# New orders of the same steps on five engines, and 66 scheduled warm-up matmuls in place of 138

**Profile.** The page is one execution under the profiler, slowest core; times in us unless marked ns, Lnnn a source line. Parts: engine busy times, 40 slices in busy tenths (PEclk is TensorE's granted clock), DMA queues, the critical chain, the costliest instruction groups (busy, mean ns, idle before and its releaser), DMA issues.

```text
span 298.8 us, 4891 instructions; the slowest of 8 cores (290.3 to 298.8 us)
## 1 busy us (share of the span) xinstructions
PE 233.1 (78%) x1593; PEld 156.9 (53%) x1607; DVE 188.8 (63%) x885; ACT 118.1 (40%) x257; POOL 62.5 (21%) x87
## 2 busy tenths in 40 slices
PE   0059769187988588699998999998789987989971
PEld 0054434044953344459887988684457664544530
DVE  3999599863239747734255379444954499789322
ACT  1007544025440541664115312547068123566731
POOL 8600100112032000200003400045111132244521
PEclk9999979665799867959999999999689999587999
DMA  4679820000451000200010400022000505000011
GB/s 90 149 267 283 252 87 2 1 0 2 153 210 62 1 2 1 94 15 0 2 35 33 180 0 4 0 109 105 0 4 15 200 2 212 2 2 3 0 37 35
DMA packets 10751, 19.82 MB, mean 66 GB/s; under 512 B 2208, under 2 KB 4324, under 8 KB 10214
## 3 DMA queue, kind: packets, MB, share of 16 engines
q1 hardware_dynamic: 10726, 19.51, 19.8%
HBM read 9.45 MB, written 0.52 MB: 33 GB/s over the span
## 4 chain that ended last, share of the span: by engine, by line
PE 55%; DVE 23%; ACT 6%; issue 6%; POOL 5%; DMA 3%; SPq 1%; ACTq 0%; POOLq 0%; DVEq 0%
PE bank L1400 9%; PE bank L1443 8%; PE bank L1265 7%; DVE rowmax L672 6%; PE bank L1383 4%; PE bank L1457 4%; PE bank L1423 4%; PE bank L1365 4%; PE bank L1238 3%; ACT work L1122 3%; DMA cvec<-in_cond_64t 2%; PE bank L1272 2%; DVE raw L530 2%; DVE raw L536 2%; DVE raw L538 2%
## 5 line engine op out<-in xcount | busy, mean ns | idle before, releaser
L1122 ACT ACTIVATE work<-bank 128x512 f32<-128x512 f32 x84 | 43.6, 609 | 30.2 <-PE bank L1383 30.0
L672 DVE TENSOR_REDUCE rowmax<-bank 128x2 f32<-128x512 f32 x64 | 39.9, 672 | 9.6 <-PE bank L1365 9.4
L1238 PE MATMUL bank<-big_k,ident_bf 128*128 128x512 bf16 x92 | 27.5, 410 | 11.6 <-DVE rowmax L672 5.1
L1400 PE MATMUL bank<-work,vp 128*32 128x256 f32 x384 | 31.6, 484 | 1.5 <-ACT work L1145 1.2
L1365 PE MATMUL bank<-ks,qs 63*128 63x256 f32 x192 | 23.6, 342 | 5.1 <-ACT work L1122 3.2
L1383 PE MATMUL bank<-qs,ks 64*128 64x256 f32 x192 | 22.8, 336 | 5.2 <-DVE rowmax L672 1.7
L1365 PEld LDWEIGHTS bank<-ks,qs 63*128 63x128 f32 x192 | 15.8, 207 | 17.0 <-issue 8.4
L1383 PEld LDWEIGHTS bank<-qs,ks 64*128 64x128 f32 x192 | 15.1, 201 | 16.8 <-issue 11.0
L669 DVE CUSTOM_DVE_ANT_0 c1t<-bank,big_q 128x256 bf16<-128x256 f32 x64 | 22.8, 419 | 0.0
L1400 PEld LDWEIGHTS bank<-work,vp 128*32 128x32 f32 x384 | 13.6, 133 | 14.1 <-issue 9.5
L1238 PEld LDWEIGHTS bank<-big_k,ident_bf 128*128 128x128 bf16 x103 | 8.9, 101 | 23.1 <-DVE rowmax L672 5.9
(11 more groups left out here) (248 smaller groups left out, 487.2 us busy)
## 6 DMA issues: line engine op xcount, KB each, us to landing
qs<-parts SPq DMA_DIRECT2D x18, 256.0 KB, 2.5
ks<-parts SPq DMA_DIRECT2D x18, 256.0 KB, 2.5
staged_in<-in_w_in SPq DMA_DIRECT2D x2, 768.0 KB, 5.5
parts<-in_w_gate SPq DMA_DIRECT2D x1, 1024.0 KB, 11.9
parts<-in_w_hid SPq DMA_DIRECT2D x1, 1024.0 KB, 14.6
w_down<-in_w_down SPq DMA_DIRECT2D x1, 1024.0 KB, 15.3
staged_in<-in_w_in SPq DMA_DIRECT2D x1, 1024.0 KB, 7.0
w_out<-in_w_out SPq DMA_DIRECT2D x3, 256.0 KB, 14.3
```

The costliest lines, as they stand in the source:

```text
L672: a = dve.tensor_reduce(tops.rearrange("p (t a) -> p t a", a=1), bank[:, :].rearrange("p (t s) -> p t s", t=TC), AX, ALU.max)
L1122: act.activation(tile, scores, ACT.Exp, scale=HD ** -0.5).then_inc(L.probs.of(b), 1)
L1238: pe.matmul(bank[:, :], ident_bf[:], big_k[:, :, :].rearrange("p c s -> p (c s)"), start=True, stop=True)
L1400: m = pe.matmul(pv_bank[HW * i:HW * (i + 1), (k % 2) * S:(k % 2 + 1) * S], of.vp[:, c, DC * (j % HALF) + j // HALF, :], probs_tile(n, b, j ...
```

**Timings so far.**

| | before |
|---|---|
| time, median of 2 runs | 300.27 us (296.3 and 304.25) |
| the profiled execution's own time | 300.95 us |
| its span, slowest core (core 2) | 298.8 us |
| spans of the cores | 290.3 to 298.8 us |
| mean granted TensorE clock of the cores | 0.895 (core 2) to 0.934 |
| TensorE matmul busy | 233.1 us (78%), 1593 instructions |
| VectorE / ScalarE / GpSimd busy | 188.8 / 118.1 / 62.5 us |
| chain that ended last, TensorE matmuls | 55% of the span |
| chain that ended last, VectorE | 23% |
| chain that ended last, ScalarE / issue / GpSimd / DMA | 6% / 6% / 5% / 3% |

**Task.**

```python
def reference(x, cond, ...):       # x (16, 256, 256), 16 heads of 16
    x = x + L0(x, cond)            # low-rank map through an orthogonalized 64x64 matrix
    x = x + L1(x, cond)            # rmsnorm, attention, Wo, rmsnorm, swiglu (hidden 1024)
    x = x + L2(x, cond)            # attention, coherence gate tanh(x Wc1) Wc2, field term, Wout
    x = x + L3(x, mask, cond)      # masked attention, Wo, rmsnorm, modulation from cond
    return x

def attention(x, Wq, Wk, Wv, Wo):  # the part that L1, L2 and L3 share
    q, k, v = heads(x @ Wq.T), heads(x @ Wk.T), heads(x @ Wv.T)
    p = softmax(einsum('bhld,bhmd->bhlm', q, k) / 4)
    return merge(einsum('bhlm,bmhd->bhld', p, v)) @ Wo.T
```

**Change tried.** It reorders the steps in all five lists and gives other counts in `FILL`: 66 matmuls in 14 places for 138 in 36. `pv` calls `fill` only at an even step, so the entries at `pv` 1 and 3, 44 matmuls in either version, issue nothing: 94 are issued before and 22 after. `v` and `coh1` on TensorE get explicit waits for the transposed activations and the split weights, since `k` no longer always stands ahead of `v` or `coh1`, which relied on its waits. No matmul, activation or transfer of the computation itself is added or removed. The lists of VectorE, ScalarE, GpSimd and SyncE, left out here, follow the new TensorE list. Among the differences: `2.0:v` and `2.0:coh1` leave the place between `2.0:q` and `2.0:k`, `2.1:v` and `2.1:coh1` that between `2.1:q` and `2.1:k`, `1.1:v` follows `1.1:k`, and `3.0:wo` stands beside `3.1:wo` at the end.

```diff
--- before.py
+++ after.py
@@ -44,53 +44,52 @@
 
 ORDER = {
     "tensor": """
-        1.0:ortho 1.0:rank 1.0:cond 1.0:turn 1.1:mix 1.1:cond 1.0:xT 1.1:xT 1.0:q 1.0:k 1.0:v 1.1:q 1.1:v 1.1:k 1.0:smax:0-15
-        1.1:smax:0-1 1.0:probs:0-7 1.1:smax:2-5 1.0:probs:8-9 1.0:pv:0-1 1.0:probs:10-15 1.1:smax:6-9 1.0:pv:2-3 1.1:smax:10-15
-        1.1:probs:0-1 1.0:wo 1.1:probs:2-9 1.0:yT 1.1:pv:0-1 1.1:probs:10-13 1.0:ffn:0-1 1.1:probs:14-15 1.0:ffn:2-7 1.1:pv:2-3
-        1.0:down:0-5 1.1:wo 1.0:down:6-7 2.0:xT 1.1:yT 2.0:q 2.0:v 2.0:coh1 2.0:k 2.0:coh2 1.1:ffn:0 2.0:sumv 1.1:ffn:1 1.1:down:0
-        1.1:ffn:2-3 2.0:smax:0-3 1.1:down:1-3 2.0:smax:4-9 1.1:ffn:4-5 2.0:smax:10-11 1.1:ffn:6-7 1.1:down:4 2.0:probs:0-3 1.1:down:5
-        2.0:probs:4-7 2.0:smax:12-13 1.1:down:6-7 2.0:pv:0 2.1:xT 2.0:pv:1 2.0:smax:14-15 2.1:q 2.1:v 2.1:coh1 2.1:k 2.0:probs:8-9
-        2.1:coh2 2.1:sumv 2.0:probs:10-15 2.1:smax:0-3 2.0:pv:2-3 2.1:smax:4-13 2.0:wo 2.1:smax:14-15 2.1:probs:0-7 3.0:xT 3.0:mod
-        2.1:probs:8-9 2.1:pv:0-1 2.1:probs:10-15 3.0:q 3.0:k 2.1:pv:2-3 3.0:v 2.1:wo 3.0:smax:0-3 3.1:mod 3.0:smax:4-7 3.1:xT
-        3.0:smax:8-9 3.1:q 3.1:k 3.1:v 3.0:smax:10-15 3.0:probs:0-7 3.1:smax:0-7 3.0:pv:0-1 3.0:probs:8-11 3.1:smax:8-9 3.0:probs:12-15
-        3.1:smax:10-13 3.1:probs:0-1 3.1:smax:14-15 3.0:pv:2-3 3.1:probs:2-7 3.0:wo 3.1:probs:8-9 3.1:pv:0-1 3.1:probs:10-15 3.1:pv:2-3
-        3.1:wo""",
+        1.0:ortho 1.0:rank 1.0:cond 1.0:turn 1.1:mix 1.0:xT 1.1:cond 1.0:q 1.0:k 1.1:xT 1.0:v 1.1:q 1.1:k 1.0:smax:0-13 1.1:v
+        1.0:probs:0-1 1.0:smax:14-15 1.0:probs:2-5 1.1:smax:0-1 1.0:probs:6-7 1.1:smax:2-7 1.0:pv:0 1.0:probs:8-9 1.0:pv:1
+        1.0:probs:10-13 1.1:smax:8-9 1.0:probs:14-15 1.1:smax:10-15 1.0:pv:2-3 1.1:probs:0-7 1.0:wo 1.1:probs:8-11 1.1:pv:0-1 1.0:yT
+        1.1:probs:12-15 1.1:pv:2 1.0:ffn:0-2 1.1:pv:3 1.0:ffn:3-4 1.0:down:0-2 1.1:wo 1.0:ffn:5-7 1.0:down:3-7 2.0:xT 1.1:yT 2.0:q
+        2.0:k 1.1:ffn:0-3 1.1:down:0-1 2.0:smax:0-1 1.1:down:2 2.0:smax:2-7 1.1:ffn:4-5 1.1:down:3 2.0:smax:8-9 1.1:ffn:6-7
+        2.0:smax:10-13 1.1:down:4-7 2.0:probs:0-3 2.0:smax:14-15 2.1:xT 2.0:v 2.1:q 2.1:k 2.0:coh1 2.0:probs:4-7 2.0:coh2
+        2.0:probs:8-11 2.0:pv:0-1 2.0:probs:12-13 2.1:smax:0-1 2.0:probs:14-15 2.0:sumv 2.1:smax:2-7 2.0:pv:2-3 2.1:coh1 2.1:v
+        2.1:smax:8-13 2.1:coh2 2.0:wo 2.1:probs:0-1 2.1:smax:14-15 2.1:sumv 2.1:probs:2-7 3.0:xT 2.1:pv:0-1 2.1:probs:8-11 3.0:q
+        2.1:probs:12-15 3.0:k 2.1:pv:2-3 3.0:smax:0-1 3.0:v 3.0:smax:2-5 2.1:wo 3.0:smax:6-9 3.1:mod 3.0:smax:10-11 3.1:xT 3.0:mod
+        3.1:q 3.1:k 3.0:probs:0-1 3.0:smax:12-13 3.0:probs:2-3 3.0:smax:14-15 3.1:v 3.0:probs:4-7 3.1:smax:0-3 3.0:pv:0-1
+        3.0:probs:8-9 3.1:smax:4-7 3.0:probs:10-13 3.1:smax:8-11 3.0:probs:14-15 3.1:smax:12-15 3.1:probs:0-3 3.0:pv:2 3.1:probs:4-5
+        3.0:pv:3 3.1:probs:6-11 3.1:pv:0 3.1:probs:12-13 3.1:pv:1 3.1:probs:14-15 3.1:pv:2-3 3.0:wo 3.1:wo""",
     "vector": """
...
 
 
 
 FILL = {
-    (1, 'probs', 0, 1): 4, (1, 'probs', 4, 0): 3, (1, 'probs', 8, 1): 4, (1, 'pv', 1, 1): 12, (1, 'pv', 2, 0): 1, (1, 'pv', 3, 0):
-    6, (1, 'q', 0, 0): 1, (1, 'smax', 0, 0): 6, (1, 'smax', 0, 1): 2, (1, 'smax', 4, 0): 8, (1, 'smax', 6, 0): 1, (1, 'smax', 8, 0):
-    2, (1, 'smax', 10, 0): 2, (1, 'smax', 12, 0): 2, (1, 'smax', 14, 0): 3, (1, 'wo', 0, 0): 1, (1, 'xT', 0, 1): 2, (2, 'probs', 8,
-    0): 8, (2, 'probs', 8, 1): 4, (2, 'pv', 1, 0): 6, (2, 'pv', 1, 1): 4, (2, 'pv', 3, 1): 14, (2, 'q', 0, 0): 1, (2, 'smax', 0, 1):
-    3, (2, 'smax', 10, 1): 2, (2, 'smax', 12, 1): 2, (2, 'wo', 0, 1): 8, (2, 'xT', 0, 0): 4, (3, 'probs', 0, 0): 1, (3, 'probs', 2,
-    0): 2, (3, 'pv', 1, 1): 2, (3, 'pv', 2, 1): 7, (3, 'q', 0, 1): 2, (3, 'smax', 6, 0): 1, (3, 'smax', 8, 1): 1, (3, 'wo', 0, 1): 6}
+    (1, 'probs', 2, 1): 1, (1, 'probs', 10, 0): 1, (1, 'pv', 1, 1): 12, (1, 'pv', 3, 0): 6, (1, 'smax', 6, 0): 1, (1, 'smax', 8, 0):
+    11, (2, 'pv', 1, 0): 6, (2, 'pv', 1, 1): 4, (2, 'pv', 3, 1): 14, (2, 'xT', 0, 0): 2, (3, 'probs', 14, 0): 2, (3, 'pv', 1, 1): 2,
+    (3, 'smax', 0, 0): 2, (3, 'smax', 6, 1): 2}
 
 ONCE = ("turn", "ortho", "top", "shares")
 FI = 0.3 * 0.7
@@ -1339,9 +1338,14 @@
                     if what == "v":
 
                         bank = head.wait_free(pe, n, b, "v")
+                        pe.wait_ge(*L.xt.at(b, 2))
+                        if n > 1:
+                            pe.wait_ge(s_lo, later_split[n, "w_in"])
                         in_parts(of, x_lo[n].at(b, 1), lambda part, *rest: tokens_first(bank, w_in[part][:, 2], *rest)).then_inc(head.sem, 1)
                     if what == "coh1":
                         bank = head.wait_free(pe, n, b, "coh1")
+                        pe.wait_ge(*L.xt.at(b, 2))
+                        pe.wait_ge(s_lo, later_split[n, "w_in"])
                         in_parts(of, x_lo[n].at(b, 1), lambda part, *rest: outputs_first(bank, w_in[part][:, 3], *rest)).then_inc(head.sem, 1)
                     if what == "coh2":
```

More of the change, by code:

```diff
@@ L55 @@
-        3.0:smax:8-9 3.1:q 3.1:k 3.1:v 3.0:smax:10-15 3.0:probs:0-7 3.1:smax:0-7 3.0:pv:0-1 3.0:probs:8-11 3.1:smax:8-9 3.0:probs:12-15
-        3.1:smax:10-13 3.1:probs:0-1 3.1:smax:14-15 3.0:pv:2-3 3.1:probs:2-7 3.0:wo 3.1:probs:8-9 3.1:pv:0-1 3.1:probs:10-15 3.1:pv:2-3
-        3.1:wo""",
-    "vector": """
[L59 to L68, removed]
@@ L69 @@
-    "scalar": """
[L70 to L76, removed]
+        1.0:ortho 1.0:rank 1.0:cond 1.0:turn 1.1:mix 1.0:xT 1.1:cond 1.0:q 1.0:k 1.1:xT 1.0:v 1.1:q 1.1:k 1.0:smax:0-13 1.1:v
@@ new lines @@
+        3.1:q 3.1:k 3.0:probs:0-1 3.0:smax:12-13 3.0:probs:2-3 3.0:smax:14-15 3.1:v 3.0:probs:4-7 3.1:smax:0-3 3.0:pv:0-1
+        3.0:probs:8-9 3.1:smax:4-7 3.0:probs:10-13 3.1:smax:8-11 3.0:probs:14-15 3.1:smax:12-15 3.1:probs:0-3 3.0:pv:2 3.1:probs:4-5
+        3.0:pv:3 3.1:probs:6-11 3.1:pv:0 3.1:probs:12-13 3.1:pv:1 3.1:probs:14-15 3.1:pv:2-3 3.0:wo 3.1:wo""",
+    "vector": """
+        1.0:top 1.0:ortho 1.0:shares 1.0:cond 1.0:xn 1.1:cond 1.0:xT 1.1:xn 1.0:q 1.0:k 1.1:xT 1.1:q 1.1:k 1.0:smax:0-7 1.0:neg:0
+        1.0:smax:8-15 1.0:neg:1 1.1:smax:0-7 1.0:pv:1 1.1:neg:0 1.0:rz:0 1.0:norm:0 1.1:smax:8-15 1.1:neg:1 1.0:pv:3 1.0:rz:1
+        1.0:norm:1 1.0:oT 1.0:wo 1.0:yn 1.1:pv:1 1.0:yT 1.1:pv:3 1.1:rz:0-1 1.0:ffn:0-2 1.1:norm:0-1 1.1:oT 1.1:wo 1.0:ffn:3 1.1:yn
+        1.0:ffn:4-7 1.0:down:7 2.0:xT 1.1:yT 2.0:q 2.0:k 1.1:ffn:0-3 2.0:smax:0-7 1.1:ffn:4-5 2.0:smax:8-9 1.1:ffn:6 2.0:neg:0
+        1.1:ffn:7 2.0:smax:10-13 1.1:down:7 2.1:xT 2.0:smax:14-15 2.0:neg:1 2.1:q 2.1:k 2.0:coh3 2.0:pv:1 2.1:smax:0-1 2.0:rz:0
+        2.1:smax:2-6 2.0:pv:3 2.0:norm:0 2.0:rz:1 2.1:smax:7 2.0:norm:1 2.1:neg:0 2.1:smax:8-9 2.0:oT 2.1:smax:10-15 2.1:neg:1
+        3.0:xT 2.1:coh3 2.1:pv:1 3.0:q 2.1:rz:0 2.1:norm:0 3.0:k 2.1:pv:3 2.1:rz:1 2.1:norm:1 3.0:smax:0-1 2.1:oT 3.0:smax:2-7
+        3.0:neg:0 3.1:xT 3.0:smax:8-10 3.1:q 3.0:smax:11 3.1:k 3.0:smax:12-15 3.0:neg:1 3.1:smax:0-3 3.0:pv:1 3.1:smax:4-7 3.1:neg:0
+        3.1:smax:8-15 3.1:neg:1 3.0:pv:3 3.0:rz:0-1 3.0:norm:0-1 3.1:pv:1 3.0:oT 3.1:rz:0 3.1:norm:0 3.1:pv:3 3.1:rz:1 3.1:norm:1
+        3.1:oT 3.0:resid 3.1:resid""",
@@ new lines @@
+    "scalar": """
+        1.0:top 1.0:rank 1.0:squares 1.0:turn 1.1:mix 1.0:xT 1.1:squares 1.0:q 1.0:k 1.1:xT 1.0:v 1.1:q 1.1:k 1.1:v 1.0:probs:0-15
+        1.1:probs:0-10 1.0:wo 1.1:probs:11 1.0:yT 1.1:probs:12-15 1.0:ffn:0 2.0:split 1.0:ffn:1-2 1.1:wo 1.0:ffn:3-7 2.0:xT 1.1:yT
+        2.0:q 2.0:k 1.1:ffn:0-7 2.0:probs:0-3 2.1:xT 2.0:v 2.1:q 2.1:k 2.0:coh1 2.0:probs:4-7 2.0:coh2 2.0:probs:8-15 2.0:sumv
+        2.1:coh1 2.1:v 2.1:coh2 3.0:split 2.0:wo 2.1:probs:0-1 2.1:sumv 2.1:probs:2-7 3.0:xT 2.1:probs:8-11 3.0:q 2.1:probs:12-14
+        3.0:k 2.1:probs:15 3.0:v 2.1:wo 3.1:xT 3.1:mod 3.1:q 3.1:k 3.0:probs:0 3.0:mod 3.0:probs:1-2 3.0:expo:0 3.0:probs:3
+        3.0:expo:1 3.1:v 3.0:expo:2 3.0:probs:4-13 3.0:expo:8-9 3.0:probs:14-15 3.0:expo:10 3.1:probs:0-1 3.1:expo:0 3.1:probs:2-4
+        3.1:expo:1-2 3.1:probs:5-13 3.1:expo:8-10 3.1:probs:14-15 3.0:squares 3.1:squares""",
@@ L77 @@
     "gpsimd": """
-        1.0:squares 1.1:squares 2.0:split 1.0:yn 1.1:yn 2.0:v 2.0:vsum 2.0:field 2.1:v 2.1:vsum 3.0:split 2.1:field 2.0:norm:1 2.0:wo
-        3.0:mod 2.1:norm:1 2.1:wo 3.1:mod 3.0:cap:0-2 3.0:cap:8-10 3.1:cap:0-2 3.0:squares 3.1:cap:8-10 3.0:resid 3.1:squares""",
+        1.0:squares 1.1:squares 1.0:yn 2.0:split 1.1:yn 2.0:v 2.0:vsum 2.0:field 2.0:norm:1 2.1:v 2.1:vsum 2.0:wo 2.1:field
+        3.0:split 2.1:norm:1 2.1:wo 3.0:cap:0-2 3.1:mod 3.0:cap:8-10 3.1:cap:0-2 3.0:mod 3.1:cap:8-10 3.0:squares 3.1:squares
@@ L80 @@
+        3.0:resid""",
     "sync": """
-        1.0:stack:0-1 1.1:stack:0-1 1.0:max:0-1 1.1:max:0-1 3.0:load 2.0:stack:0-1 2.0:max:0-1 2.1:stack:0-1 2.1:max:0-1 3.0:stack:0-1
-        3.0:max:0 3.1:stack:0-1 3.0:max:1 3.1:max:0-1 3.0:resid 3.1:resid""",
+        1.0:stack:0-1 1.1:stack:0-1 1.0:max:0-1 1.1:max:0-1 3.0:load 2.0:stack:0-1 2.0:max:0-1 2.1:stack:0-1 2.1:max:0-1
```

(2 more changed lines are left out.)

**Forecast.** It took TensorE, with handoffs to VectorE's row maxima and ScalarE's exponentials, as most often on the chain that ended last. Sum: 300.3 - 3 (fills) - 4 (order) + 3.4 (clock) = 296.7 us, range 286 to 304.

**Outcome.** Faster: a run takes 6.7% less time than it did.

| | before | after |
|---|---|---|
| time, median | 301.35 us (10 runs, 296.3 to 304.25) | 278.36 us (11 runs, 276.54 to 280.62) |
| ratio after / before | | 0.9326, 95% interval 0.9277 to 0.9375 |
| spans of the cores in the profiled execution | 290.3 to 298.8 us | 265.9 to 276.2 us |
| mean granted clock of the cores | 0.895 to 0.934 | 0.905 to 0.931 |

The kernel is faster by 6.7%.

The account below looks back on a forecast made before the run.

Parts of the forecast that it names:

- Fills: TensorE's filling matmuls: 94 issued become 22; on the chain they hold up 4.7 us at most, counted as 3 us gained.
- Order: Layer 2, `v` and `coh1` behind `k`: scores begin 2.8 us sooner, layer 1's batch 1 gains 1.4; of 7 us, 4 counted.
- The clock: Where TensorE now pauses, the clock may stay at half: two `pv` blocks slip at 1.7 us each, 3.4 us lost.
- The way to the slower side: Thinned fills leave layers 2 and 3 at low clock: eight blocks cost 13.6 us, about 307 us; slower by over 2%: 0.20.

**Why the prediction was wrong.**

**The main cause.** The prediction gave 296.7 us, and 278.36 were measured. The new orders make the kernel faster: they put one batch's ready work where TensorE had waited for the other's row maxima and exponentials. With that TensorE stands idle less and its clock stays up more, and 72 of the 94 fills (matmuls whose results nobody reads) are no longer needed. With the new fill counts in both, the new orders in place of the old give 310.0 to 278.4 us, a ratio of 0.933 / 1.046 = 0.89. With layer 1's order new it was 298.1 us, with layers 1 and 2 289.0: the gain is spread over the layers. Which single moves carry it stays open, except for one, and so does how much belongs to TensorE's list and how much to those of the other engines.

The balance of TensorE from the first `q` on, on cores of middle span (us; own is busy time without fills), shows it. The time ahead of the first `q` is left out, as it takes 70 to 76 us on the cores of either kernel.

| | length | own | fills | idle | time of the kernel |
|---|---|---|---|---|---|
| before | 218.6 | 161.4 | 25.4 | 31.8 | 301.35 |
| new fills alone | 228.4 | 174.3 | 7.9 | 46.2 | 310.02 |
| new orders alone | 208.1 | 156.6 | 25.1 | 26.4 | 287.58 |
| changed kernel | 198.5 | 163.0 | 6.1 | 29.4 | 278.36 |

From the second row to the fourth the orders save 29.9 us: 16.8 of idle time, 11.3 of own work, the same matmuls at a higher clock and closer together, and 1.9 of fills. In the same two kernels TensorE's matmuls waited 6.2 us for row maxima in place of 13.0, 4.4 for exponentials in place of 8.3, and 0.4 for the transposed attention output in place of 6.1. Against the kernel before, the changed one has 19.4 us less of fills and only 2.4 less of idle time, at nearly the same own work: work stands where fills stood.

**Fills, counted as a gain of 3 us by themselves: wrong sign.** In the old orders, thinning the fills made the kernel slower, ratio 1.046 (1.033 to 1.059). When 17.5 us of fills left, 14.4 us of idle time came, and own work became 12.9 us longer as the clock fell. Only in the new orders is thinning worth something: 287.6 to 278.4 us, 3.5%. The prediction allowed 4.7 us at most from fills that it saw on the chain of work that ended last. That chain has 9.6 us of fills (3.2%), 7.0 without those at the start that stay, and in the changed kernel still 3.1%. So it proves nothing of their cost: it puts a matmul down as work whether or not something else would have held that place. The prediction also took the idle time around the exponentials as TensorE's. It is ScalarE's wait for TensorE, 30.2 us; the wait of TensorE itself ahead of fills was 11.6.

**Order, counted as 4 of 7 us, from `k` ahead of `v` and `coh1`: the step that failed.** It held that each batch's scores in layer 2 begin 2.8 us sooner when `k` comes first. With this move alone the kernel took 300.5 us, ratio 1.010 (1.002 to 1.019). `k` was done 2.8 us sooner, but the scores began 1.2 us later in batch 0 and 0.6 sooner in batch 1 (counted from the batch's first `q`), and 0.1 sooner in layer 1's batch 1, where 1.4 had been counted. The scores stand in the same list behind `ffn` steps or exponential steps of the other batch, and `v` and `coh1` were still in front of them. TensorE was busy for 38.99 of the 40.90 us of the stretch that holds the scores of batch 0, so hardly anything there could close up. What helps is to carry `coh1` and what hangs on it out of that dense stretch into the attention behind it, and `v` behind the scores. In a kernel of 298.1 us that let the scores begin 2.9 to 3.8 us sooner in batch 0 and 3.3 in batch 1, and gave 295.7, a gain of 1.4% by the ratios, which is hardly more than the noise. The sum had no term for the rest of the five lists, which brought most of the gain. The trace could have priced the room: from the first `q` on, before, TensorE had 218.6 us, of which 161.4 were its own work, so 57 us went to fills and idle time; the change closed that to 35 (198.5 less 163.0).

**The clock, counted as a loss of 3.4 us: it was not lost.** In the changed kernel the mean clock is 0.921 on one die and 0.923 on the other, for 0.917 and 0.917 before, with 72 fills fewer. The worry was right for the old orders: there the same fills gave 0.864 and 0.862. In the new orders TensorE's own work does what the fills did, but for the last stretch, where the clock is 0.87 for 0.91. The Trainium skill, page "TensorE: Matmul & The Clock Gate", section "What's actually happening", says that throttled is the default state and activity releases it. The traces agree: fills raise the clock (0.940 with 94 of them and 0.922 with 22, in the same new orders), and so does own work drawn closer together (0.863 in the old orders and 0.922 in the new, with the same 22 fills).

**The way to the slower side.** It gave 307 us if layers 2 and 3 fell to the low clock without the fills, at a cost of 13.6 us. With the fills alone thinned the kernel took 310.0 us, but not quite that way: own work grew by 6.4 us in layers 2 and 3 and by 6.2 in layer 1's attention, and idle time grew too. That the number came so near is in part luck. The change came without this loss because the orders came along. The two parts were added as if independent, and they are not.

**What to carry to other kernels.**

Fills and the order of the work are one decision: a fill is free only where its engine would wait anyway, and it stops being free as soon as a better order closes that wait, so retune the fills after the order and never judge them alone. When a step is moved up in the list of an engine that takes its steps in order, look at what stands between it and the step that needs it: if that stretch is dense, as here, the move is worth nothing, and the thing to try is to carry other work out of the stretch into one with waits. Price a new order first by the busiest engine's span less its own work, by stretch: that is the room, here 57 us, of which 22 were won. Compare stretches only with their counts of matmuls beside them, since a new order also carries work from one to another.

**What the runs showed of the hardware.**

A `pv` block (32 matmuls) took 1.91 us at a granted clock of 1.00 and 3.57 us at 0.50, 1.87 times. A fill matmul by itself is given as 379 ns at the full clock and up to 634 at half of it, 1.67 times (the profile models the end of a matmul). So the low clock cost less than a factor of two. The granted clock has only the two levels 1.2 and 2.4 GHz in all these traces, on all eight cores. Per core it was low for about 49 us in the kernel before, 84 with the fills alone thinned, 35 with the new orders and the old fills, and 44 in the changed kernel (span times twice the missing share of the clock, mean of the cores). The kernel with the best clock, 0.940, was not the fastest: with its 72 more fills it took 9 us more. The Trainium skill, page "PSUM — Partial Sum Buffer", section "Engine vs sequencer instructions", says that matmuls start and complete in program order. The traces fit this: in the new orders 4.96 us of fills in one stretch made that stretch 3.8 us longer.
